# A finer weave of the expert layer's first pass with the last recurrence, and waits moved across a block boundary

**Profiler page.** The page is one execution under the profiler, slowest core; times in us unless marked ns, Lnnn a source line. Parts: engine busy times, 40 slices in busy tenths (PEclk is TensorE's granted clock), DMA queues, the critical chain, the costliest instruction groups (busy, mean ns, idle before and its releaser), DMA issues. The chain is left out here.

```text
span 2309.6 us, 32317 instructions
## 1 busy us (share of the span) xinstructions
PE 1833.0 (79%) x10626; PEld 1154.1 (50%) x10626; DVE 1581.2 (68%) x3257; ACT 851.8 (37%) x1804; POOL 787.2 (34%) x627
## 2 busy tenths in 40 slices
PE   0887897899789879978987997898666534499978
PEld 0544454455445445544544554554434324399963
DVE  3224588569668856965895696589569836477756
ACT  0253343345334324524442452434322113366632
POOL 0000043214303321430332143034218874566641
PEclk9778989899899989999998998999877665599989
DMA  4000000000000000000000000000012224676667
GB/s 135 0 1 10 0 2 1 20 0 1 10 11 1 1 20 1 1 10 11 1 1 20 1 1 10 11 1 1 12 35 96 88 95 146 214 227 188 179 210 275
DMA packets 82180, 118.20 MB, mean 51 GB/s; under 512 B 12682, under 2 KB 68814, under 8 KB 81873
## 3 DMA queue, kind: packets, MB, share of 16 engines
q1 hardware_dynamic: 68416, 79.67, 11.1%
q0 software_dynamic: 13056, 35.68, 4.1%
q10 hardware_dynamic: 528, 0.52, 0.1%
HBM read 66.66 MB, written 51.27 MB: 51 GB/s over the span
## 5 line engine op out<-in xcount | busy, mean ns | idle before, releaser
L652 DVE TENSOR_TENSOR_SCAN s_buf<-r_work,kvb 128x512 f32<-128x512 f32 x256 | 351.9, 1377 | 1.7 <-POOL p_buf L830 1.5
L830 POOL TENSOR_TENSOR p_buf<-s_buf,r_work 128x512 f32<-128x512 f32 x128 | 152.7, 1193 | 453.8 <-DVE s_buf L652 446.3
L906 ACT ACTIVATE probs<-bank_s,nmx 128x256 f32<-128x256 f32 (+1 forms) x512 | 186.6, 450 | 109.3 <-DVE nmx L515 108.0
L830 POOL TENSOR_TENSOR r_work<-s_buf,r_work 128x512 f32<-128x512 f32 x128 | 158.2, 1238 | 194.4 <-DVE s_buf L652 194.1
L795 POOL TENSOR_TENSOR rstd<-vare,mhalf 128x4 f32<-128x4 f32 x48 | 48.4, 1008 | 455.9 <-DVE vare L448 455.8
L924 ACT ACTIVATE pt<-bank_s 128x1024 f32<-128x1024 f32 (+1 forms) x128 | 117.4, 918 | 213.3 <-PE bank_s L1214 213.3
L641 DVE TENSOR_TENSOR kvb<-r_work,bank 128x512 f32<-128x512 f32 x256 | 174.3, 681 | 18.9 <-PE bank L1332 11.0
L1877 POOL DMA_INDIRECT y_rows<-w_in_ys,m_y_idx x144 | 141.7, 984 | 85.4 <-ACT w_in_ys L1958 48.3
L515 DVE TENSOR_REDUCE nmx<-bank_s 128x4 f32<-128x1024 f32 (+1 forms) x128 | 137.4, 1073 | 45.6 <-PE bank_s L1164 45.2
L1056 PE MATMUL bank_s<-wmask,ident_b 128*128 128x512 bf16 x356 | 108.7, 461 | 44.6 <-DVE vare L448 34.1
L1331 PE MATMUL bank<-v_hi,sel_v 128*128 128x512 f32 x256 | 129.3, 505 | 17.8 <-DVE kvb L641 11.0
(11 more groups left out here) (398 smaller groups left out, 4280.2 us busy)
## 6 DMA issues: line engine op xcount, KB each, us to landing
m_xs<-x_rows SPq DMA_DIRECT2D x146, 144.0 KB
w_lo<-y_rows SPq DMA_DIRECT2D x4, 2048.0 KB, 21.7
w_hi<-y_rows SPq DMA_DIRECT2D x4, 2048.0 KB, 24.3
w_in_ys<-in_w SPq DMA_DIRECT2D x17, 256.0 KB, 4.1
x_new<-in_x SPq DMA_DIRECT2D x8, 512.0 KB, 3.7
x_after_rwkv<-x_b SPq DMA_DIRECT2D x8, 512.0 KB, 3.7
out<-m_x_all SPq DMA_DIRECT2D x8, 512.0 KB, 4.0
m_x_all<-x_after_rwkv SPq DMA_DIRECT2D x7, 512.0 KB, 4.4
```

Of the source, the lines that this page charges most:

```text
L652: V.tensor_tensor_scan(s_buf[:, n % 2, 1:S + 1], dec[:, n // HD, :], kvb[:, n % 2, :], 0.0, ALU.mult, ALU.add).then_inc(sem["state"], 1)
L830: G.tensor_tensor(p_slot(n), s_buf[:, n % 2, 0:S], rf[:, n // HD, :], ALU.mult).then_inc(sem["rs"], 1)
L906: ins = A(probs[:, n % 2, x, h * w:h * w + w], score_banks[n % 2][:, x, h * w:h * w + w], ACT.Exp, bias=nmx[:, n, 2 * x + h:2 * x + h + 1])
```

**Starting point.**

| what | before |
|---|---|
| time, median of 3 runs | 2316.97 us (2314.55 to 2326.53) |
| the profiled execution: time | 2311.39 us |
| the profiled execution: span | 2309.6 us |
| granted TensorE clock, mean | 0.893 |
| PE busy | 1833.0 us (79%) |
| DVE busy | 1581.2 us (68%) |
| ACT busy | 851.8 us (37%) |
| POOL busy | 787.2 us (34%) |

**Computes.**

```python
x = x + _layernorm(_L1_attn_ref(_layernorm(x), ...))      # the RWKV recurrence
# expert layer, per token:
scores = sigmoid(xt @ gate_w.T); biased = scores + gate_b
_, idx = lax.top_k(biased, 4)
w = take(scores, idx); w = w / sum(w) * 2.5
y = sum over chosen experts e of w_e * (silu_and_mul(xt @ w13_e.T) @ w2_e.T)
y = y + _silu_and_mul(xt @ w13_s.T) @ w2_s.T              # shared expert
x = x + _layernorm(y)
```

**Modification.** One string for the end becomes four, one for each engine; they are alike but for GpSimd's. In steps, the old order was

```diff
-ORDER_END = "rrrrrrrarrrrrrarararararararararararararararaarararararararararararararararararararararararararararararara"
+ORDER_END = dict(
+    tensor="rrrrararaarararaararaararararrarararararrarararararrararararrarararararrarararararrarararrararrararrararra",
+    vector="rrrrararaarararaararaararararrarararararrarararararrararararrarararararrarararararrarararrararrararrararra",
+    gpsimd="rrrrararaarararaararaararararrarararararrarararararrararararrarararararrarararararrararrarrrrrrrrrraaaaaaa",
+    scalar="rrrrararaarararaararaararararrarararararrarararararrararararrarararararrarararararrarararrararrararrararra",
+)
...
             store(B - 1)
-            sp.wait_ge(sem["x_out"], B * 16)
-            for par in range(2):
-                n = len(range(par, EARLY, 2))
-                sp.wait_ge(rows_out[par], 16 * NT * TOPK * n)
-                sp.wait_ge(e_y_out[par], 16 * n)
...
# second block
         @block.sync
         def _(sp):
+            def load_late_x(b):
+                if EARLY + b == B - 1:
+                    sp.wait_ge(x_stored, 16 * B)
+                sp.dma_start(x_tok[b], rows(x3[EARLY + b:EARLY + b + 1])).then_inc(x_in[b], 16)
+
+            if LATE > 1:
+                load_late_x(0)
             sp.dma_start(ident[:], t["c_ident"]).then_inc(loaded, 16)
...
-            for b in range(min(2, LATE)):
-                sp.dma_start(x_tok[b], rows(x3[EARLY + b:EARLY + b + 1])).then_inc(x_in[b], 16)
+            if LATE < 3:
+                load_late_x(LATE - 1)
+            else:
+                load_late_x(1)
...
+            sp.wait_ge(x_stored, 16 * B)
+            for par in range(2):
+                sp.wait_ge(rows_out[par], 16 * NT * TOPK * len(range(par, EARLY, 2)))
+                sp.wait_ge(y_stored[par], 16 * len(range(par, EARLY, 2)))
             load_weights(0)
...
-            end = table_row(mybir.EngineType.SP, 3, slice(0, NE), N_ROWS - P)
-            for e in range(NE):
+            end = table_row(mybir.EngineType.SP, 3, slice(0, NE // 2), N_ROWS - P)
+            for e in range(NE // 2):
                 sp.dma_start(x_rows[bass.ds(end[e], P)], xs[:, GROUP - 1, :]).then_inc(rows_empty, 16)
...
         @block.vector: start_stats(0) moved from ahead of weights_low(0) to the first place in the block
...
         @block.scalar, after the late batches:
+            sc.wait_ge(list_ready, 1)
+            end = table_row(mybir.EngineType.Activation, 3, slice(NE // 2, NE), N_ROWS - P)
+            for e in range(NE // 2):
+                sc.dma_start(x_rows[bass.ds(end[e], P)], xs[:, GROUP - 1, :]).then_inc(rows_empty, 16)
```

More of the change, by code:

```diff
@@ L83 @@
 )
-ORDER_END = "rrrrrrrarrrrrrarararararararararararararararararaarararararararararararararararararararararararararararara"
+ORDER_END = dict(
[4 more added lines that the diff above has]
+)
 def weave(order, attention, rwkv):
@@ L100, in weave, with batches_woven @@
     assert not steps["a"] and not steps["r"]
-def batches_woven(eng, order, attention_ffn, rwkv_head, rwkv_tail, expert_rows):
+def batches_woven(eng, order, order_end, attention_ffn, rwkv_head, rwkv_tail, expert_rows):
     weave(order, [(STEPS_A, attention_ffn(0))], [])
@@ L107, in batches_woven @@
         weave(order, [(STEPS_A, attention_ffn(b))], [(STEPS_HEAD, rwkv_head(b - 1)), (STEPS_TAIL, rwkv_tail(b - 1))])
-    weave(ORDER_END, [(STEPS_ROWS, expert_rows())], [(STEPS_HEAD, rwkv_head(B - 1)), (STEPS_TAIL, rwkv_tail(B - 1))])
+    weave(order_end, [(STEPS_ROWS, expert_rows())], [(STEPS_HEAD, rwkv_head(B - 1)), (STEPS_TAIL, rwkv_tail(B - 1))])
 def program(nc, t, out):
@@ L119, in program @@
         rows_out = [ctx.enter_context(nc.semaphore(f"rows_out{i}")) for i in range(2)]
-        mid_token_layers(nc, t, x3, x_rows, y_shared, before, rows_out)
-        expert_layer(nc, t, x3, x_rows, y_rows, y_shared, before, rows_out, out)
+        y_stored = [ctx.enter_context(nc.semaphore(f"y_stored{i}")) for i in range(2)]
+        x_stored = ctx.enter_context(nc.semaphore("x_stored"))
+        mid_token_layers(nc, t, x3, x_rows, y_shared, before, rows_out, y_stored, x_stored)
+        expert_layer(nc, t, x3, x_rows, y_rows, y_shared, before, rows_out, y_stored, x_stored, out)
 class Own:
@@ L143, in end, with mid_token_layers @@
         assert self.n == self.per, f"{self.n} links in a batch, not {self.per}"
-def mid_token_layers(nc, t, x3, x_rows, y_shared, before, rows_out):
+def mid_token_layers(nc, t, x3, x_rows, y_shared, before, rows_out, y_stored, x_stored):
     with ExitStack() as ctx:
@@ L152, in mid_token_layers @@
         bank = [score_banks[i // 2][:, i % 2, :] for i in range(4)] + [ctx.enter_context(nc.psum_tensor(f"bank{i}", [P, 512], F32)) for i in range(4, 8)]
-        sem = {n: ctx.enter_context(nc.semaphore(n)) for n in PER}
+        sem = {n: ctx.enter_context(nc.semaphore(n)) for n in PER if n != "x_out"}
         loaded = ctx.enter_context(nc.semaphore("loaded"))
@@ L163, in mid_token_layers @@
         e_x_in = [ctx.enter_context(nc.semaphore(f"e_x_in{i}")) for i in range(2)]
-        e_y_out = [ctx.enter_context(nc.semaphore(f"e_y_out{i}")) for i in range(2)]
         ident = sb("ident", [P, P])
@@ L359, in store @@
                 sp.wait_ge(sem["x_final"], at(b, "x_final", 1))
-                sp.dma_start(rows(x3[bass.ds(b, 1)]), x_b[:]).then_inc(sem["x_out"], 16)
+                sp.dma_start(rows(x3[bass.ds(b, 1)]), x_b[:]).then_inc(x_stored, 16)
             sp.dma_start(x_new[:], rows(t["x"][0:1])).then_inc(sem["x_in"], 16)
@@ L369, in load_early_x @@
             def load_early_x(b):
-                sp.wait_ge(sem["x_out"], 16 * (b + 1))
+                sp.wait_ge(x_stored, 16 * (b + 1))
                 sp.dma_start(e_x[b % 2], rows(x3[b:b + 1])).then_inc(e_x_in[b % 2], 16)
@@ L374, in store_shared @@
                 sp.wait_ge(sem["fy_sb"], after("fy_sb", 2 * b + 2))
-                sp.dma_start(rows(y_shared[b:b + 1]), e_y[b % 2]).then_inc(e_y_out[b % 2], 16)
+                sp.dma_start(rows(y_shared[b:b + 1]), e_y[b % 2]).then_inc(y_stored[b % 2], 16)
             sp.wait_ge(sem["a_final"], B)
@@ L780, in expert_rows @@
                 yield from STEPS_ROWS[:8]
-            batches_woven(ve, ORDER["vector"], attention_ffn, rwkv_head, rwkv_tail, expert_rows)
+            batches_woven(ve, ORDER["vector"], ORDER_END["vector"], attention_ffn, rwkv_head, rwkv_tail, expert_rows)
         @block.gpsimd
@@ L861, in expert_rows @@
                         yield name
-            batches_woven(gp, ORDER["gpsimd"], attention_ffn, rwkv_head, rwkv_tail, expert_rows)
+            batches_woven(gp, ORDER["gpsimd"], ORDER_END["gpsimd"], attention_ffn, rwkv_head, rwkv_tail, expert_rows)
         @block.scalar
@@ L964, in rwkv_head @@
                 if not (isinstance(b, int) and b == 0):
-                    sc.wait_ge(sem["x_out"], at(b, "x_out", 0))
+                    sc.wait_ge(x_stored, at(b, "x_out", 0))
                 A(x_b[:], x_tok[:], ACT.Copy).then_inc(sem["x_kept"], 1)
@@ L1031, in expert_rows @@
                     if b >= 2:
-                        sc.wait_ge(e_y_out[b % 2], 16 * (b // 2))
+                        sc.wait_ge(y_stored[b % 2], 16 * (b // 2))
                     for j, src in enumerate((A0, A1)):
@@ L1037, in expert_rows @@
                 yield from STEPS_ROWS[:8]
-            batches_woven(sc, ORDER["scalar"], attention_ffn, rwkv_head, rwkv_tail, expert_rows)
+            batches_woven(sc, ORDER["scalar"], ORDER_END["scalar"], attention_ffn, rwkv_head, rwkv_tail, expert_rows)
         @block.tensor
@@ L1426, in expert_rows @@
                 yield from STEPS_ROWS[:8]
-            batches_woven(pe, ORDER["tensor"], attention_ffn, rwkv_head, rwkv_tail, expert_rows)
+            batches_woven(pe, ORDER["tensor"], ORDER_END["tensor"], attention_ffn, rwkv_head, rwkv_tail, expert_rows)
 PER2 = dict(
@@ L1437, with expert_layer @@
 PER4 = dict(y_odd=1, y_sum=1, y_mean=1, y_normed=1, x_final=1, x_out=16)
-def expert_layer(nc, t, x3, x_rows, y_rows, y_shared, before, rows_out, out):
+def expert_layer(nc, t, x3, x_rows, y_rows, y_shared, before, rows_out, y_stored, x_stored, out):
     with ExitStack() as ctx:
@@ L1634, in _, with start_stats @@
             own = Own(ve, own_done, 0)
+            def start_stats(b):
+                ve.wait_ge(x_in[b % 2], 16 * (b // 2 + 1))
+                for i in range(NT):
+                    ins = V.bn_stats(st[:, i, :], x_tok[b][:, i, :])
+                own.link(ins, tick)
+                for i in range(NT):
+                    ins = V.bn_aggr(mv[:, i, :], st[:, i, :])
+                own.link(ins)
+                V.tensor_scalar(vare[:], mv[:, :, 1], EPS, None, ALU.add).then_inc(sem["var"], 1)
+            start_stats(0)
             ve.wait_ge(loaded, 16 * N_LOAD)
@@ L1650, in weights_low @@
                 V.tensor_tensor(w_lo[:, c:c + WE], w_raw[:, n % W_RING, :], w_hi[:, c:c + WE].bitcast(F32), ALU.subtract).then_inc(w_split, 1)
[L1652 to L1661, removed]
```

(1 more changed line is left out.)

**Estimate beforehand.** It took PE to bound the last recurrence's projections and DVE the scans, with POOL close. Terms +18 - 7 - 2.5 - 1.5 - 4 gave +3 us; leaning a little under that, it predicted 2317 us, range 2299 to 2332.

**Effect.** The edit cost 0.84% of the run time.

| | before | after |
|---|---|---|
| time, median | 2317.38 us | 2340.01 us |
| ratio, with 95% interval | | 1.0084 (1.0063 to 1.0106) |
| span of the profiled execution | 2309.6 us | 2328.5 us |
| the head of the last recurrence (its transposes on PE) begins | 1676.11 us | 1674.51 us |
| first scan, from the head's begin | 32.68 us | 56.82 us |

What follows compares the result with a forecast made beforehand.

Steps and rivals of the forecast that it cites:

- sum of +3 us: Whole kernel: +18 head, -7 scans, -2.5 tail, -1.5 block's end, -4 stores of empty rows, against the kernel before.
- the warning that 14 scatters would follow the root: Block's end: 14 scatters follow the root, some 18 us, against 17 us from variance to last scatter before.
- The first scan comes 18 us later: Last recurrence's head: batch 0's products on in-order PE, about 15 us, plus row-chain waits put the first scan 18 us later.
- worst case: Head: row steps waiting across four engines stall every projection; first scan 30 us later, 2332 us; slower by over 0.5%: 0.20.
- The scan stage loses about 7 us: Scans: DVE is the limit; row steps moved out, others moved in from the tail, so the stage loses about 7 us.
- Some 2.5 us less in the tail: Tail: routing no longer stands before the variance on DVE, about 2.5 us less.
- The block's end gains no more than 1.5 us: Block's end: final x 10 us earlier, but scatters follow; gains only the dropped wait for landed scatters, about 1.5 us.
- Eight stores fewer on the chain, 4 us: Second block: halving SyncE's empty rows takes eight issues off the chain, 0.37 us and a gap each, 4 us.
- The weights still gate the normalising: Second block: statistics come sooner, but normalising still waits for the weights; no size given.

**Why the prediction was right or wrong.**

The forecast was 2317 us (2299 to 2332), from a sum of +3 us, and the time was 2340. It failed in three terms above all. The delay of the first scan was put at 18 us and was 24.1, because its waits were priced at about 3 us and were 11.3; the scans were to give back 7 us and gave back 1.0; and the block's end was to gain 1.5 us and lost 2.3. A fourth, the stores of empty rows in the second block, was put at 4 us, and the whole block gained 1.9. The direction of the head's and the tail's terms, and the warning that 14 scatters would follow the root, were right.

**The main cause.** The new order makes the kernel wait twice. With the old order put back and all the rest kept, the time was 2314.36 us, a ratio of 0.9973 to the kernel before, against 1.0084: the order carries the whole loss. It has two parts. First, batch 0's row steps stand ahead of and between the last recurrence's projections, and the first scan comes 24.1 us later after the head's begin (56.8 against 32.7 us), made up of 12.9 us more work and 11.3 us more idle time on TensorE. The scans and the tail give back 3.8 us of it. Second, GpSimd takes the tail's roots ahead of its scatters, stands idle 10.8 us for the variance, and ends the block with 14 scatters; with the roots woven among the scatters again the block ended 12.7 us earlier and the time was 2324.73 us. The first block ends 22.6 us later than before the change, counted from the head's begin: 12.7 us of it are the roots, and the other 9.9 us are what is left of the later first scan.

**"The first scan comes 18 us later": the mechanism right, the size too small.** It was 24.1 us. The forecast counted some 15 us of row products on TensorE and 3 us of waits. TensorE's busy time ahead of the first scan rose by 12.9 us (batch 0's gate-up products took 3.3 us, the down products 2.0), so the products were a little under the forecast, and its idle time rose by 11.3 us, almost four times the 3 us that it had for waits. This is the step that failed in the head. TensorE stood idle for 10.6 us ahead of batch 0's transposes, against 3.4 us in that place before; then for 1.3 us for ScalarE's copies of them, for 1.7 and 2.7 us for ScalarE's results of the projections (2.8 and 0.8 us before), and for 2.8 us for batch 1's normalised rows. With only the four steps up to the router products early, the first projection was 13.9 us later, of which 5.6 us were products, and the time was 2321.17 us, a ratio of 1.0012 (0.9987 to 1.0036) against 0.9973 (0.9945 to 1.0) with the old order. This wait was priced only in the forecast's worst case, 30 us and 2332 us, which stood at the range's edge.

**"The scan stage loses about 7 us": wrong.** It lost 1.0 us. (The stage took 131.1 to 131.3 us in three kernels with the new order, and 132.1, 132.2 and 136.2 us in three with the old.) VectorE's work there fell by 5.5 us of the 7, but its idle time rose by 4.5. The forecast took VectorE for the only limit, with GpSimd at 17.4 of 20 us beside it. The change gave GpSimd 10.6 us more in that stage, to 110 of 131 us, and a scan waits until GpSimd has read the state of the one two before it; VectorE's waits for GpSimd rose by 1.8 us, those for TensorE by 2.2 and those for ScalarE by 1.2. Which of the added steps makes VectorE wait is not shown, since no run took them out of the scans alone.

**"Some 2.5 us less in the tail": right.** Batch 4's routing no longer stands ahead of the variance on VectorE. From the last scan's end to the variance it was 42.4 us and is 39.6.

**"The block's end gains no more than 1.5 us": the sign was wrong.** The forecast saw that 14 scatters follow the root, 18 us, and then let the dropped wait for landings count as a gain. It was none: from the last scatter's issue to the next block's first DMA it was 7.81 or 7.82 us in the kernel before, in the change and in all five other kernels, with the waits and without. So what SyncE waited for was there before the rest of the barrier. From the variance to the last scatter it became 18.3 us instead of 16.0, and so to the second block 26.1 us instead of 23.8. And the forecast compared only with the kernel before, where scatters of batch 3 were still queued. In the new order they were done, and the step's true price was what the weave would have had without it: 12.7 us. Put alone into the old order, it cost 12.1 us (59.8 instead of 47.7 us from the tail's first root to the second block) and the ratio was 1.0061, against 0.9973 with the old order; that is a rise of some 20 us, and what lies beyond the 12 is not explained.

**"Eight stores fewer on the chain, 4 us": too large.** Half of the 16 stores of empty rows went from SyncE to ScalarE. The stage from the first store to the next load went from 11.4 to 11.2 us, and with fewer values to read ahead of it about 0.9 us was won in all. Each store took longer to issue while two queues issued (0.8 us instead of 0.5), and the last landed after 4.4 us instead of 2.6. The Trainium skill, in "DMA: Bandwidth & Descriptors", section "Issuing engines are not separate DMA queues", says that DMAs of several issuing engines interleave on the same 16 engines and that only issue time is saved. The trace fits that, and shows that even of the issue time only 2.1 of 8.6 us was saved.

**"The weights still gate the normalising": right.** In the second block the statistics of its first batch came first, and the normalising still began 10.2 us after the block's first DMA, behind the weights' split; before it was 11.4.

In sum, from the head's begin to the experts' tiles: +24.1 in the head, -1.0 in the scans, -2.8 in the tail, +2.3 to the second block, -1.9 in it, so +20.7 us, and the ratio of times gives 19.5. Of the 17.7 us between this and the forecast's sum of 3, the head has 6.1, the scans 6.0, the block's end 3.8 and the second block 2.1; the tail gave back 0.3.

**What to carry to other kernels.**

Between engines that each run a fixed order, an inserted step costs its work and also the wait for its own inputs, here about as much again: before a chain of dependent steps is woven into another, add up its latency through all engines, and look at what stands behind it. An engine that is off the critical path but issues the last thing that a barrier waits for must never idle while it has such work queued; take the urgent step when its input is there, and fill the time until then. A wait that is removed is worth something only if its end was later than everything else that the same barrier needs.

**What the runs showed of the hardware.**

- From GpSimd's last indirect DMA to the first DMA of the next block it was 7.81 or 7.82 us in all seven kernels, whatever SyncE waited for. What fills that time is not shown.
- Two queues storing side by side took 0.8 us for each issue instead of 0.5 for one queue alone, and the last landing took 4.4 us instead of 2.6.
- With one projection moved ahead of 24 small products on TensorE, the granted clock some 20 us later was another, in one profile of each order: the same eight products took 3.67 us at a granted clock of 1.00, and 5.3 us in a stretch at 0.72.
- At a granted clock of 0.50, TensorE took 1.97 us for eight transposes and 3.59 us for 16 router products; at 1.00, 1.09 and 1.96 us.
